# Key blocks of nine chunks, split pieces on GpSimd, and parts of the output projection moved by a turn

### What does this kernel compute?

```python
q = x @ wq.T + bq            # x: layer norm of the input; k and v alike
q2 = (q @ wiq.T + biq)       # k2, v2 alike; heads of 64
mask = full((N, N), -inf); mask[src, dst] = softplus(w)[edge_type - 1]   # the last edge of a cell wins
attn = softmax(q2 @ k2.T * scale + mask)
x = x + (attn @ v2) @ wo.T + bo
gamma = mean(abs(W)); Wq = clip(round(W / (gamma + 1e-5)), -1, 1)        # of W1 and of W2
out = x + relu(layernorm(x) @ Wq1.T + b1) @ Wq2.T + b2
```

### What does the change do?

Blocks of keys have nine chunks instead of eight, so there are 11 of them instead of 13. `b1` has a semaphore of its own, so that ScalarE no longer waits for it ahead of its first evictions. GpSimd's copies and subtractions of 1024 columns are issued as two of 512 and four of 256. `split_out(6)` and `split_out(7)` move to the turn before. The sum of the gammas over the partitions is taken in that turn too, in two spare columns of its bank, and the thresholds, `signs(0, 0, 0)`, `signs(0, 0, 1)` and their ternaries move up into the last turn. TensorE's order of the output projection changes, and `make_mask(0)` goes to the end of the first turn's projections on VectorE.

```diff
--- before.py
+++ after.py
...
 CH = E // P
-CPI = 8
+CPI = 9
 BLOCKS = -(-CH // CPI)
...
 LOSER = float(1 << 18)
-COMPARED = (range(0, 3), range(3, 6), range(6, 8))
+COMPARED = (range(0, 3), range(3, 6), range(6, 9))
 STAGE1, STAGE2, STAGE3 = 3 * KO, 4 * KO, 4 * KO + 2 * PAIRS
...
         h2_made = [sem(f"h2_made{n}") for n in range(NT)]
-        b1_max, b1_all = sem("b1_max"), sem("b1_all")
+        b1_in, b1_max, b1_all = sem("b1_in"), sem("b1_max"), sem("b1_all")
         ffn_in = [[sem(f"ffn_in{m}{u}") for u in range(2)] for m in range(2)]
...
                         fetch_keys(1)
-                        sp.dma_start(b1c[:], b1).then_inc(const_in, 16)
+                        sp.dma_start(b1c[:], b1).then_inc(b1_in, 16)
                         sp.wait_ge(moments, 3)
...
 
+            def pieces(n):
+
+                return [slice(j * D // n, (j + 1) * D // n) for j in range(n)]
+
             def split_slot(slot, loads, done):
...
                 pool.wait_ge(slab_done, done)
-                g.tensor_copy(w_hi[:, slot], raw[:, slot]).then_inc(pool_hi, 1)
+                for at in pieces(2):
+                    ins = g.tensor_copy(w_hi[:, slot, at], raw[:, slot, at])
+                ins.then_inc(pool_hi, 1)
                 pool.wait_ge(pool_hi, next(halved))
-                g.tensor_tensor(w_lo[:, slot], raw[:, slot], w_hi[:, slot].bitcast(F32),
-                                ALU.subtract).then_inc(pool_lo, 1)
+                for at in pieces(4):
+                    ins = g.tensor_tensor(w_lo[:, slot, at], raw[:, slot, at], w_hi[:, slot, at].bitcast(F32), ALU.subtract)
+                ins.then_inc(pool_lo, 1)
 
...
                 pool.wait_ge(w_hi_made, STAGE2 + 4 + k - 2)
-                g.tensor_tensor(wo_lo[:, k - 3], raw[:, WO_IN_SLOT[k % 3]], wo_hi[:, k - 3].bitcast(F32),
-                                ALU.subtract).then_inc(wo_lo_made[k - 3], 1)
+                for at in pieces(4):
+                    ins = g.tensor_tensor(wo_lo[:, k - 3, at], raw[:, WO_IN_SLOT[k % 3], at],
+                                          wo_hi[:, k - 3, at].bitcast(F32), ALU.subtract)
+                ins.then_inc(wo_lo_made[k - 3], 1)
 
...
 
-            eng.wait_ge(const_in, 32)
+            eng.wait_ge(const_in, 16)
 
...
                 if i == TURNS - 1:
-                    split_out(6)
+                    eng.wait_ge(gsum_all, 2)
+                    signs(0, 0, 0)
                 exp(p, 0)
...
                 if i == TURNS - 1:
-                    split_out(7)
-                    eng.wait_ge(gsum_all, 2)
-                    signs(0, 0, 0)
+                    signs(0, 0, 1)
                 gamma(2)
...
                     split_out(5)
+                    split_out(6)
                 project_out(i, 0)
...
                 gamma(1)
+                if i == PAIRS:
+                    split_out(7)
                 project_out(i, 1)
...
 
-            signs(0, 0, 1)
             signs(1, 1, 0)
...
                 if s == 2:
-                    dve.wait_ge(const_in, 32)
+                    dve.wait_ge(b1_in, 16)
                     step(v.tensor_reduce(hs[:, 0:1], b1c[:], AX.X, ALU.max, apply_absolute_value=True))
...
                     if p == 0:
-                        if k % 2 == 0:
+                        if k in (2, 4):
                             make_mask(k // 2)
...
                 dve.wait_ge(gsum_all, 1)
-                step(v.tensor_scalar(gsum[:], bank[BANK_GSUM][:, 0:2], 1.0 / (F * D), None, ALU.mult))
+                step(v.tensor_scalar(gsum[:], bank[BANK_GSUM][:, N:N + 2], 1.0 / (F * D), None, ALU.mult))
                 v.tensor_scalar(thr[:], gsum[:], EPS, 0.5, ALU.add, ALU.mult).then_inc(gsum_all, 1)
+
+            def ternary(t, u, m):
+
+                dve.wait_ge(sgn_made, t * 2 + m + 1)
+
+                if m == 0:
+                    wait(dve, hid_done, t - 1)
+                else:
+                    wait(dve, y_step, t - 1)
+                v.scalar_tensor_tensor(out=tern[:, m, u], in0=stream[:, 2 * m + u], scalar=thr[:, m:m + 1],
+                                       in1=sgn[:, m, u], op0=ALU.is_gt, op1=ALU.min).then_inc(tern_made, 1)
 
...
                     thresholds()
+                    ternary(0, 0, 0)
                 mask_scores(p, 0)
...
                     sum_magnitudes()
+                if i == TURNS - 1:
+                    ternary(0, 0, 1)
                 mask_scores(p, 2)
...
                     split_pair(0)
+                    make_mask(0)
                 pv_sum(f, 0)
...
 
-            def ternary(t, u, m):
-
-                dve.wait_ge(sgn_made, t * 2 + m + 1)
-
-                if m == 0:
-                    wait(dve, hid_done, t - 1)
-                else:
-                    wait(dve, y_step, t - 1)
-                v.scalar_tensor_tensor(out=tern[:, m, u], in0=stream[:, 2 * m + u], scalar=thr[:, m:m + 1],
-                                       in1=sgn[:, m, u], op0=ALU.is_gt, op1=ALU.min).then_inc(tern_made, 1)
-
             def residual(k):
...
 
-            ternary(0, 0, 0)
-            ternary(0, 0, 1)
             ternary(1, 1, 0)
...
                 wait(pe, pv_summed, p * 2 - 1 + h)
+                if p == PAIRS - 2 and h == 1:
+                    pe.wait_ge(gsum_made, 1)
+                    t_.matmul(bank[BANK_GSUM][:, N:N + 2], ones[:], gsum[:], start=True, stop=True).then_inc(gsum_all, 1)
                 if p == PAIRS - 1 and h == 1:
...
             last = PAIRS - 1
-            for y in range(2):
-                out_part(y, (6,))
-            pe.wait_ge(gsum_made, 1)
-            pe.wait_ge(pv_summed, 2 * PAIRS - 2)
-            t_.matmul(bank[BANK_GSUM][:, 0:2], ones[:], gsum[:], start=True, stop=True).then_inc(gsum_all, 1)
             out_part(2, range(4))
...
             out_part(2, range(4, 7))
-            out_part(3, range(3))
+            for y in range(2):
+                out_part(y, (6,))
             pv(last, 0)
             pv(last, 1)
-            out_part(3, range(3, 7))
-            out_part(4, range(2))
+            out_part(3, range(7))
 
...
                 out_part(y, (KO - 1,))
-            out_part(4, range(2, KO))
+            out_part(4, range(KO))
             out_part(5, range(6))
...
```

### What does the profiler show before the change?

One profiled execution on the slowest core, in us unless ns is written; L12 is line 12 of the kernel. 1 busy time (PEld: TensorE's weight loads), 2 busy tenths in 40 slices (PEclk: granted clock), 3 DMA queues, 4 the chain that ended last, 5 costly groups with the idle time before them and its releaser, 6 DMA issues.

```text
span 545.1 us, 8109 instructions
## 1 busy us (share of the span) xinstructions
PE 479.0 (88%) x2611; PEld 367.7 (67%) x2611; DVE 355.5 (65%) x746; ACT 318.3 (58%) x547; POOL 197.6 (36%) x171
## 2 busy tenths in 40 slices
PE   0989799999996288898889887988999999999992
PEld 0989799998885186787778665875555555555551
DVE  4586656566653587778777884686756756556552
ACT  7354687667764156666776662417575665665741
POOL 4778577666677245535354521100110100000001
PEclk9999899999999588999899998999999999999998
DMA  8984999989892835253535152203566565665613
GB/s 280 369 281 161 395 390 351 327 308 356 330 362 98 325 119 192 84 188 117 192 126 204 60 190 117 87 29 122 191 225 194 192 219 191 206 206 184 222 42 115
DMA packets 38020, 113.76 MB, mean 209 GB/s; under 512 B 7206, under 2 KB 11500, under 8 KB 37996
## 3 DMA queue, kind: packets, MB, share of 16 engines
q1 hardware_dynamic: 34828, 113.41, 58.6%
q0 software_dynamic: 3168, 0.06, 0.4%
HBM read 108.82 MB, written 4.62 MB: 208 GB/s over the span
## 4 chain that ended last, share of the span: by engine, by line
PE 48%; DVE 17%; DMA 14%; ACT 8%; issue 5%; POOL 5%; SPq 2%; POOLq 0%; ACTq 0%
PE bank L1258 15%; PE bank L1291 15%; DMA mask_table<-value,cell 7%; DVE probs L869 6%; PE bank L1062 5%; PE bank L1063 5%; PE bank L1064 5%; DMA stream<-in_ffn_slabs 4%; POOL mask_table L422 4%; ACT probs L573 3%; DVE pT_lo L877 3%; DVE probs L860 2%; PE bank L1182 2%; ACT stream L526 1%; DMA hT_lo<-mask_table 1%
## 5 line engine op out<-in xcount | busy, mean ns | idle before, releaser
L422 POOL DMA_INDIRECT mask_table<-value,cell x99 | 106.1, 1071 | 46.2 <-issue 23.0
L974 DVE SCALAR_TENSOR_TENSOR tern<-stream,thr,sgn 128x1024 f16<-128x1024 f32 x64 | 79.3, 1280 | 18.6 <-PE bank L1291 18.5
L1258 PE MATMUL bank<-h_hi,tern 128*128 128x384 f16 (+2 forms) x272 | 83.6, 317 | 2.6 <-DVE h_lo L994 2.6
L1258 PE MATMUL bank<-h_lo,tern 128*128 128x384 f16 (+2 forms) x272 | 83.6, 317 | 0.0
L526 ACT ACTIVATE stream<-stream 128x1024 f32<-128x1024 f32 x64 | 67.6, 1058 | 24.9 <-DMA stream<-in_ffn_slabs 24.5
L553 ACT ACTIVATE sgn<-stream,thr 128x1024 f16<-128x1024 f32 x64 | 69.7, 1133 | 0.0
L1062 PE MATMUL bank<-hT_hi,w_hi 128*128 128x384 f32 x184 | 62.5, 339 | 6.2 <-DVE w_lo L753 6.2
L573 ACT ACTIVATE probs<-probs,sm 128x384 f32<-128x384 f32 x48 | 29.2, 610 | 58.7 <-DVE sm L860 57.9
L1063 PE MATMUL bank<-hT_lo,w_hi 128*128 128x384 f32 x184 | 62.2, 338 | 0.0
L1064 PE MATMUL bank<-hT_hi,w_lo 128*128 128x384 f32 x184 | 62.1, 337 | 0.0
L1291 PE MATMUL bank<-tern,act_hi 128*128 128x512 f16 x192 | 57.3, 379 | 1.1 <-DVE act_lo L1027 1.1
(11 more groups left out here) (160 smaller groups left out, 981.2 us busy)
## 6 DMA issues: line engine op xcount, KB each, us to landing
stream<-in_ffn_slabs SPq DMA_DIRECT2D x128, 512.0 KB, 4.4
raw<-in_w_slabs SPq DMA_DIRECT2D x56, 512.0 KB, 5.6
probs<-key_scratch SPq DMA_DIRECT2D x12, 512.0 KB, 6.9
mask_table<-zeros SPq DMA_DIRECT2D x4, 576.0 KB, 7.9
mask_table<-value,cell POOLq DMA_INDIRECT x99, 5.5
xs<-in_x SPq DMA_DIRECT2D x3, 512.0 KB, 4.8
out<-xs SPq DMA_DIRECT2D x6, 256.0 KB, 2.2
hT_lo<-mask_table SPq DMA_DIRECT2D x2, 384.0 KB, 5.2
```

Of the source, the lines that this page charges most:

```text
L422: g.indirect_dma_start(out=tables[t], out_offset=bass.IndirectOffsetOnAxis(ap=cell[:, c:c + 1], axis=0), in_=value[:, c:c + 1], in_offset= ...
L974: v.scalar_tensor_tensor(out=tern[:, m, u], in0=stream[:, 2 * m + u], scalar=thr[:, m:m + 1], in1=sgn[:, m, u], op0=ALU.is_gt, op1=ALU.min ...
L1258: ins = t_.matmul(bank[BANK_HID + u][:, at], tern[:, 0, u, ko * P:(ko + 1) * P], h[:, ko, at], start=(ko == 0 and part == 0), stop=(ko == ...
```

### What were the times without the change?

| | before |
|---|---|
| median of 3 runs | 550.35 us (547.33 to 550.55) |
| profiled execution, own time / span | 547.18 us / 545.1 us |
| PE busy | 479.0 us (88%) |
| DVE busy | 355.5 us (65%) |
| ACT busy | 318.3 us (58%) |
| POOL busy | 197.6 us (36%) |

### What was predicted before the run?

TensorE was taken as the bound, busy 479 of 545.1 us, with only idle time to save: 11.4 - 1.5 + 2 + 8 + 4 + 2 = 25.9 us, from 550.35 to 524 us, 8 chances in 10 for 514 to 535 us.

### Faster or slower?

| | before | after |
|---|---|---|
| median | 549.04 us (4 runs, 547.33 to 550.55) | 520.35 us (4 runs, 519.97 to 521.71) |
| profiled execution, own time / span | 547.18 / 545.1 us | 521.71 / 520.0 us |
| PE busy | 479.0 us (88%) | 473.3 us (91%) |
| POOL busy | 197.6 us (36%) | 215.5 us (41%) |

A forecast was written before the change was run, and what follows sets the result against it.

The forecast's parts named there:

- The turns: Waits of TensorE for VectorE's normalisations beside GpSimd's subtraction, 16.8 us in all: shorter GpSimd pieces save 8 us.
- of the other 12 I take 8: Of 12 us of normalisation waits on TensorE's path outside the disturbed first turn, 8 us are saved.
- 4.8 us wait in the first turn: Share of the 16.8 us of normalisation waits that lies in the disturbed first turn: nothing of it saved.
- The gap ahead of the first scores: TensorE's 11.4 us wait for the first mask goes, less 1.5 us for the merge, plus 2 us of clock.
- the scatters can run 12.1 us earlier, at the same pace from there on: Nine-chunk blocks move block 8's start from chunk 64 to 72, so scatters run 12.1 us earlier and the 11.4 us go.
- The clock, forecast at full behind the gap: Granted clock, 0.5 in the slice of the gap at the mask, should stay up: 2 us saved.
- The allowance of 1.5 us for the first mask's merge ahead of k: VectorE merges the first mask before the low part of k, which the scores need: 1.5 us lost.
- The output projection: The 4.0 us wait for a slab's low half goes; fuller slab queue before layer norm and earlier ternaries give 2 us.
- The semaphore of `b1` apart: Gives nothing, since the stream's transfers hold ScalarE next.
- The strongest way to the other side: GpSimd's short instructions and VectorE shut each other out, weights' low parts late: 2 us more in eight turns; 556 us altogether.
- Its other half: The tables' reads, now amid the value projection's slab loads, return half of the gap at the mask.

### Why was the prediction right in sum and wrong in its two largest terms?

The main cause of the 5.2% is that VectorE's normalisations no longer stand behind a whole subtraction of GpSimd. With the pieces alone in the kernel before, the time fell to 529.47 from 547.58 us (ratio 0.9672); with the pieces alone taken back from the changed kernel it rose to 537.96 us (ratio 0.9806 against 0.9483, some 18 us either way). The moves about the output projection are worth some 5 us (524.86 us without them), the larger key blocks some 3 us (523.16 us with blocks of eight). That is 26 of the measured 28.7 us; the rest has no run of its own.

**The turns, forecast at 8 us: 16.0 us in the traces.** The mechanism was right. A normalisation of 0.42 us took 2.57 us when it began beside a subtraction of 2.37 us, and ended just behind it; with four pieces it takes 0.7 us, so it waits 0.3 us and not the 0.6 us put down in the forecast. The Trainium skill, "SBUF — State Buffer", "Who interferes with whom", states the rule: VectorE's `tensor_scalar` in a two-port mode and GpSimd's instructions take a shared pair of ports, each for its whole instruction, and the one that comes second is blocked. By that rule what counts is the length of the GpSimd instruction, and the traces agree: turns of 17.5 (at full clock), 16.1 and 15.4 us with one, two and four pieces. What failed is the size, "of the other 12 I take 8": of 12 us of waits for normalisations behind the first turn, 8 were put down as saved. That took the labelled waits of TensorE as the bound (1.75 us a turn) and then kept a third of them for the waits that remain. But the remaining 0.3 us cost nothing: TensorE is busy for 92.4 of the 92.5 us of these turns afterwards, so it has work queued while the normalisations wait. And a second price came with the waits: in two of the six turns the granted clock averaged 0.91 instead of 1.00, so part of them ran at the lower of the two levels, 1.2 instead of 2.4 GHz, and these turns took 19.3 and 19.0 us instead of 17.5. In the two turns ahead of the second of them TensorE had been busy for 15.8 of 17.5 us each. The trace of the kernel before has these 3 us, and the forecast did not count them. With the pieces taken back two turns at 0.91 returned though the gap at the mask was short (8.1 us); with the pieces alone they were gone though it was long (11.0 us). Of the 4.8 us wait in the first turn nothing was forecast, and nothing came: with the pieces alone it is 5.0 us, and in the changed kernel, where its label says 2.5 us, the stretch from the first scores to the low part of k of pair 1 takes 17.40 us where it took 16.85.

**The gap ahead of the first scores, where TensorE waits for the mask, forecast at 11.9 us with its clock (11.4 - 1.5 + 2): about 3 us.** The step that failed is "the scatters can run 12.1 us earlier, at the same pace from there on". It read one wait for cells (2.28 us at chunk 64) as proof that cells pace the scatters. But only first chunks of a block waited for cells; the others followed at 1.27 us or more, whatever the blocks. With blocks of nine the waits for cells behind the 70th microsecond vanished, yet chunk 72 went out 6.3 us earlier (132.40 instead of 138.66), not 12.1. Of the pauses that went (some 2 us each ahead of chunks 48, 56, 64 and 72, 7.6 us in all) next to nothing was gained: from chunk 27 to the last the scatters took 104.2 us before and 103.6 us after, and between 102.2 and 104.2 us in all eight traces, 1.44 to 1.47 us each. In place of the pauses the scatters themselves took longer, 5.1 us in sum, since more of them took 1.3 to 2.0 us instead of 0.97. So the last scatter started 2.75 us earlier, and 2.1 of these were there at chunk 27 (68.67 instead of 70.79 us). It began at 175.0 to 175.7 us in the three kernels with blocks of eight and at 170.8 to 172.3 us in the five with blocks of nine. What evens the pace out stays open: in the program each scatter also waits for the one five chunks before it, into the same table, and no run changed that. The step from the last scatter to the first scores took 8.9 us before and 8.3 us after. The clock, forecast at full behind the gap, still dips: 0.7 in the slice of the gap, where it was 0.5.

**The allowance of 1.5 us for the first mask's merge ahead of k: nothing measured.** With the merge at its old place and all else as changed the kernel took 521.44 us, 0.9483 of the kernel before, the same ratio as the full change. The wait only changes its name, from the scores' maximum to the low part of k.

**The output projection, forecast at 6 us: 4.5 in the traces, 5 in the times.** Right in the mechanism, with a size somewhat too large: the 4.0 us wait for the low half of a slab is gone. With the moves undone it is back (4.6 us), and the pieces alone left it (4.6 us). A new wait of 1.3 us for the last normalisations stands in that stretch, and the clock there is 1.00 instead of 0.97.

**The semaphore of `b1` apart, forecast at nothing.** It was not tried by itself. In the changed kernel ScalarE splits its third slab 8 us earlier and then waits 11.4 us instead of 1.4 for the first stream transfer, as the forecast had it. TensorE's first wait for a low part is 4.5 to 5.0 us in the kernels with b1 apart, and 2.7 and 3.4 us in the two with b1 joined; whether b1 is why stays open.

So the sum of 25.9 us came close to the measured 28.7 us by luck, through two errors that cancel: 9 too much at the mask, 8 to 10 too little in the turns. The strongest way to the other side, that many short GpSimd instructions delay the low parts of the weights, has its premise in the trace (2.93 us for four pieces instead of 2.37) but not its end: GpSimd waits for TensorE each turn, so the half microsecond comes out of its own idle time (it is busy for 9.34 of the 15.43 us of a turn afterwards). Its other half, tables read late amid the slab loads, is not in the trace either: the first scores start 8.3 us behind the last scatter, and 8.9 us before.

### What carries over to other kernels?

Where a short VectorE instruction shows several times its own length, look which GpSimd instruction runs beside it; if the two end together, cut the GpSimd one into pieces, which costs GpSimd a little and cost nothing here, where it had idle time. Sum such waits by the period of the loop, not by the waits that are labelled, since low clock and late starts come on top. A wait for a producer at the head of each block does not show that the producer sets the pace. The most that its removal can give is the sum of these waits, not the length of a block, and it can give less: here 7.6 us of pauses went and the same chunks took 0.6 us less. Whether the pace changes is seen by dividing a long span by its items, with and without the pauses.

### What did the runs show of the hardware?

In the turns, beside a GpSimd subtraction of two SBUF operands, VectorE's fp32 `tensor_scalar` from SBUF to SBUF waited (0.42 us alone, up to 2.58 us); the subtractions of VectorE that read a PSUM bank kept their length (1.01 us for two) in the same microseconds. The Trainium skill, "SBUF — State Buffer", "Who interferes with whom", states that a VectorE instruction with at most one SBUF input, outside the two-port modes, does not contend with GpSimd, which the trace bears out. Behind the turns a subtraction of VectorE with both operands in SBUF was held up too: 1.23 us alone, 1.71 us beside a whole GpSimd subtraction, 1.43 us beside one in quarters.

Splitting costs GpSimd little: a cast of 1024 columns took 1.04 us, two of 512 took 1.17 us; a subtraction 2.37 us, four quarters 2.83 to 3.06 us, with up to two normalisations let in between.

With waits of TensorE for normalisations of 1.75 us in each of six turns, two of the turns had a mean granted clock of 0.91, in the kernel before and in the changed one with whole instructions alike (0.97 over the six in both); with waits of 0.6 to 0.8 us a turn (two pieces), or none (four), the clock was 1.00 over all six.
